# Four sequences written out instead of a loop, a last sequence without woven work, and fill matmuls in five parts

## The chip, the cores and the metric

The kernel runs on one core of a Trainium2 chip. The metric is the device time of one execution in microseconds (us): the median of three runs. The engines are TensorE (PE, with PEld for its weight loads), VectorE (DVE), ScalarE (ACT), GpSimd (POOL) and SyncE (SP), which here issues nearly all DMAs.

## The reference

Four independent sequences of 1024 tokens with 64 features go through five layers; each layer's result is computed from a layer norm of the running sum h, except the first.

```
h  = prelu((gamma * (q k^T)) v Wo + bo)            # token mixer, gamma is 1024 x 1024
h += attention with relative positions (4 heads)   # called B
h += causal attention (4 heads, rotary) + mixture of 8 SwiGLU experts, top 2   # C and M
h += cosine attention: row-wise top 64 of 1024 cosines, softmax, times values  # D
h += mixture of 8 GELU experts, top 2              # E
```

## The kernel before, in words

All data of one sequence stays in SBUF. A prologue loads the weights, splits them into a rounded part and a rest (a product is made of the two), and computes the token mixer of the first sequence. Then a loop on the device, `nc.Fori(0, B)`, runs four times over one body: each engine has its own instruction stream for it, written by hand, and the streams wait for each other with semaphores. At the end of the body all engines drain and meet at a barrier, POOL clears the semaphores, there is a second barrier, and each engine jumps back (line 840). The body runs B, C, M, D and E in this order.

The token mixer of the *next* sequence (called A) is woven into the body: its tokens are loaded after C, its query and key projections are made by TensorE between M and D (`project_tokens`, `round_tokens`, `split_queries`, `split_keys`), its values during D's start (`value_tokens`, `copy_values`), its gated 1024 x 1024 product during D's search (`retain_tokens` on TensorE, `gate_scores` on VectorE, two in each counting round), and its output projection and norm in the last rounds of E (`bring_mix`, `mix_out`, `rectified`, `first_normal`, which waits for a power computed on POOL). In the last sequence this work is done on a copy of the last tokens and its result is not used.

D looks for each row's 64 largest cosines with a threshold. COUNTS = 4 rounds count, for eight blocks of 128 rows, how many of 1024 entries reach the threshold: VectorE counts the first BY_VECTOR = 3 blocks (line 1782), ScalarE the other 5 (line 1413, a sum of signs), and VectorE then combines the counts (from line 1789 on) into the next threshold (line 1804), for which both engines wait. After that the entries next to the threshold are sorted out (lines 1419 to 1846), and a check decides with a branch of VectorE (`dve.If`, line 1855) between a fallback, which takes the maxima of each row eight at a time, and the plain cut (`only_chosen`, line 1852).

`keep_busy(n)` (line 1032) issues n matmuls of 128 x 512 whose result nobody reads. In C, 14 of them stand between the last projections and the scores. VectorE meanwhile makes the rotary embedding; each of its steps raises the semaphore C_rope, and the scores wait for C_rope 15 (line 1671's split of the keys). `AC.tensor` then writes scores, transposes and products of the causal attention (scores at lines 1120 and 1123, maxima at 1511, exponentials at 1295, transposes at 800).

SP loads the two tables of rotation for B at the head of the body (line 846), VectorE's first rotation (line 1604) needs both.

Of the kernel before, what the change touches and what calls it, by code (L numbers as in the profile page):

```python
# [35 lines left out]
E = 8  # L36
# [19 lines left out]
BY_VECTOR = 3  # L56
# [78 lines left out]
def build(nc, t, out):  # L135
    with ExitStack() as ctx:
# [590 lines left out]
        class Attend:  # L727
# [49 lines left out]
            def tensor(self, pe, scores, values, fix=None, prepare=None, make_values=None, after_scores=None):  # L777
                for kind, x, j in self.steps:
# [61 lines left out]
        with nc.Fori(0, B) as seq:  # L840
            with nc.Block() as block:  # L841

                @block.sync
                def _(sp):
# [40 lines left out]
                    for dst, src in ((region[:, LO], "m_lo"), (region[:, HI], "m_hi")):  # L885
# [25 lines left out]
                    sp.wait_ge(sem("A_mix_copied"), 2)  # L911
                    sp.wait_ge(sem("E_down"), NG + 1)
                    bring_mix(sp)
# [5 lines left out]
                    sp.wait_ge(sem("A_gate0"), 64)  # L919
                    sp.wait_ge(sem("A_gate1"), 64)  # L920
                    sp.wait_ge(sem("mix_loaded"), 16)
                    sp.wait_ge(sem("x_loaded"), 16)
                    sp.wait_ge(sem("result"), 1)
                    sp.dma_start(out[bass.ds(seq, 1)].rearrange("o (c p) d -> p (o c) d", p=P), h[:])\
# [3 lines left out]
                def _(pool):  # L928
# [12 lines left out]
                    for n in range(len(POWERS)):  # L941
# [54 lines left out]
                def _(pe):  # L996
# [130 lines left out]
                    keep_busy(14)  # L1127
# [84 lines left out]
                    value_tokens(pe)  # L1212
# [47 lines left out]
                    for n in range(2 * NG + SPLIT):  # L1260
# [6 lines left out]
                        if n in MIX_OUT_ROUNDS:  # L1267
# [10 lines left out]
                def _(act):  # L1278
# [114 lines left out]
                    round_tokens(act, next_tokens)  # L1393
# [7 lines left out]
                    copy_values(act)  # L1401
# [5 lines left out]
                    for k in range(COUNTS):  # L1407
                        act.wait_ge(sem("D_threshold"), k + 1)
                        for x in range(BY_VECTOR, NC):
                            turn = (NC - BY_VECTOR) * k + x - BY_VECTOR  # L1410
# [14 lines left out]
                    keep_mix(act)  # L1425
# [40 lines left out]
                def _(dve):  # L1466
# [276 lines left out]
                    power(v.tensor_tensor(bases[:, 1], bases[:, 1], total, ALU.mult), lambda dve: split_queries(dve, next_tokens))  # L1743
# [7 lines left out]
                    split_keys(dve, next_tokens)  # L1751
# [24 lines left out]
                    for k in range(COUNTS):  # L1776
                        now, after, of_now, of_before = threshold[k % 2], threshold[(k + 1) % 2], inverse[k % 2], inverse[(k + 1) % 2]
                        for n in range(BY_VECTOR):
                            turn = BY_VECTOR * k + n
# [8 lines left out]
                        dve.wait_ge(sem("D_counted"), BY_VECTOR * (k + 1))  # L1788
                        v.tensor_scalar(seen[:, 0:BY_VECTOR], count[:, 0:BY_VECTOR], float(LIFT), None, ALU.add)
                        dve.wait_ge(sem("D_signs"), (NC - BY_VECTOR) * (k + 1))  # L1790
# [256 lines left out]
```

## Time and profile before

| | |
|---|---|
| median of 3 runs | 2233.47 us (2231.4 to 2236.28) |
| profiled execution, its own time | 2233.54 us |
| span of the profile, first to last instruction | 2231.8 us |
| instructions | 23,080 |
| mean granted clock of TensorE | 0.842 of full speed |

Full speed of TensorE is 2.4 GHz; the granted clock is either 1.00 or 0.50 of it. Times in the views are counted from the first instruction of the profile; busy time is that of instructions that compute or move, and the idle time before one is put down to what released it.

### The profile page before, as it was taken

How to read it: one execution, taken by the hardware profiler on the slowest of the kernel's cores; microseconds unless marked ns; L12 is line 12 of the kernel's file. 1: busy time of each engine (PE TensorE's matmuls, PEld its weight loads, DVE VectorE, ACT ScalarE, POOL GpSimd, SP SyncE). 2: the span in 40 equal slices, each digit the busy share in tenths (PEclk: the TensorE clock that was granted, in tenths of full speed). 3: DMA queues.
4: the chain of work that ended last, by engine and by line, in shares of the span. 5: the costliest groups of instructions: out<-in, count | busy, mean ns of one | idle time of the engine just before them, and what ended most of it. 6: DMA issues, size and time to landing. Idle time of an engine off the chain costs nothing. (4 is left out here: it accounts for less than half of the span.)

```text
span 2231.8 us, 23080 instructions
## 1 busy us (share of the span) xinstructions
PE 1694.1 (76%) x7720; PEld 1216.4 (55%) x7720; DVE 1572.4 (70%) x2600; ACT 1184.3 (53%) x2057; POOL 491.6 (22%) x355
## 2 busy tenths in 40 slices
PE   4589877964859977974777987797386897888468
PEld 2368655623548755651545865564254785666145
DVE  5379675786568867668557967677746896766865
ACT  3147364474726636446463745456563572744646
POOL 5220001510640000421162000060154100033107
PEclk9779888787978979877887988988787897987778
DMA  7330200020041200003014020001103211000300
GB/s 284 96 93 12 85 1 5 19 108 15 6 110 48 78 15 1 5 21 111 10 45 111 12 88 1 5 19 57 66 5 91 66 47 47 1 5 20 113 10 10
DMA packets 35177, 108.49 MB, mean 49 GB/s; under 512 B 9275, under 2 KB 17789, under 8 KB 31566
## 3 DMA queue, kind: packets, MB, share of 16 engines
q1 hardware_dynamic: 33984, 103.79, 15.0%
q10 hardware_dynamic: 1053, 3.01, 0.4%
q8 instruction: 67, 1.10, 0.2%
q14 instruction: 73, 0.59, 0.1%
HBM read 71.73 MB, written 9.31 MB: 36 GB/s over the span
## 5 line engine op out<-in xcount | busy, mean ns | idle before, releaser
L829 DVE TENSOR_TENSOR probsT<-ring,probsT 128x512 fp32r<-128x512 f32 (+3 forms) x512 | 324.4, 638 | 112.8 <-ACT probsT L823 111.7
L823 ACT ACTIVATE probsT<-ring 128x512 fp32r<-128x512 f32 (+3 forms) x512 | 285.6, 558 | 200.9 <-PE ring L800 198.5
L800 PE MATMUL ring<-columns_sb,probs 128*128 128x128 f32 x1856 | 306.4, 286 | 84.5 <-ACT probs L1430 43.3
L937 POOL TENSOR_TENSOR probsT<-probs,probsT 128x512 fp32r<-128x512 f32 x224 | 291.6, 1302 | 194.3 <-ACT probsT L1282 177.6
L800 PEld LDWEIGHTS ring<-columns_sb,probs 128*128 128x128 f32 x1856 | 227.1, 146 | 172.0 <-DVE probsT L829 50.7
L1295 ACT ACTIVATE probs<-scores,nmax 128x1024 f32<-128x1024 f32 (+7 forms) x256 | 236.7, 925 | 74.5 <-DVE nmax L1511 73.4
L1511 DVE TENSOR_REDUCE nmax<-scores 128x1 f32<-128x1024 f32 (+7 forms) x256 | 252.5, 988 | 16.5 <-PE scores L1123 10.0
L501 POOL TENSOR_TENSOR st<-st,exponents 128x8 f32<-128x8 f32 (+1 forms) x25 | 51.2, 2047 | 851.8 <-DVE st L1505 691.9
L811 PE MATMUL context<-probsT,v_pad 128*128 128x512 f32 x448 | 199.9, 446 | 0.0
L1282 ACT ACTIVATE probsT<-probs 128x512 fp32r<-128x512 f32 x224 | 141.5, 632 | 89.2 <-PE context L1162 52.6
L814 PE MATMUL context<-probsT,v_pad 128*128 128x512 f32 x448 | 170.2, 380 | 0.7 <-DVE probsT L829 0.7
L1911 DVE TENSOR_TENSOR probs<-probs,ring 128x512 f32<-128x512 f32 x128 | 86.9, 686 | 85.9 <-PE ring L1151 56.4
L1012 PE MATMUL scores<-rounded,region 128*128 128x512 f32 x320 | 135.0, 422 | 9.3 <-DVE probs L1732 5.6
L1013 PE MATMUL scores<-rounded,region 128*128 128x512 f32 x320 | 131.7, 411 | 0.0
L1032 PE MATMUL ring<-k,posw_hi 128*128 128x512 f32 x352 | 128.0, 523 | 0.0
L1158 PE MATMUL context<-probsT,region 128*128 128x512 f32 x224 | 103.2, 461 | 26.1 <-POOL probsT L937 24.9
L1413 ACT ACTIVATE unread<-probs,cut 128x1024 f16<-128x1024 f32 x80 | 90.8, 1136 | 41.0 <-DVE cut L1804 24.9
L1120 PE MATMUL scores<-q_late,q 128*128 128x512 f32 (+1 forms) x192 | 75.4, 454 | 45.2 <-ACT probs L1295 23.8
L1032 PEld LDWEIGHTS ring<-k,posw_hi 128*128 128x128 f32 x352 | 89.5, 264 | 22.3
L400 PE MATMUL context<-a_retained,f_tok 128*64 128x512 f32 x128 | 69.6, 676 | 41.8 <-DVE a_retained L459 41.8
L1162 PE MATMUL context<-probsT,region 128*128 128x512 f32 x224 | 93.9, 419 | 0.0
L972 POOL MEMSET q_late<- 64x1024 f32 x4 | 3.8, 949 | 387.4 <-PE ring L1079 387.4
(369 smaller groups left out, 3740.1 us busy)
## 6 DMA issues: line engine op xcount, KB each, us to landing
region<-kept_m_hi SPq DMA_DIRECT2D x4, 2304.0 KB, 11.6
a_gate<-in_gateT SPq DMA_DIRECT2D x16, 512.0 KB, 3.4
halves<-in_gateT SPq DMA_DIRECT2D x16, 512.0 KB, 4.4
region<-kept_e_hi SPq DMA_DIRECT2D x4, 2048.0 KB, 9.3
region<-kept_m_lo SPq DMA_DIRECT2D x4, 1536.0 KB, 6.5
q_late<-q SPq DMA_DIRECT2D x16, 256.0 KB, 4.1
region<-kept_e_lo SPq DMA_DIRECT2D x4, 1024.0 KB, 4.7
region<-region SPq DMA_DIRECT2D x12, 256.0 KB, 4.5
```

Of the source, the lines that this page charges most:

```text
L800: ins = nc.tensor.transpose(R[k % 2][:, chunk(a)], probs[:, x % 2, a, chunk(j)], ident[:])
L811: nc.tensor.matmul(C[x % 2][:, w:HALF], values(x, j), probsT[:, 0, m % SPLIT, w:HALF], start=(x < 2 and j == 0), stop=False, skip_group_ch ...
L814: nc.tensor.matmul(C[x % 2][:, w:HALF], values(x, j), probsT[:, 1, m % SPLIT, w:HALF], start=False, stop=(x >= self.groups - 2 and j == last),
L823: nc.scalar.activation(probsT[:, 0, m % SPLIT, w:HALF], R[k % 2][:, w:HALF], ACT.Copy)\
L829: nc.vector.tensor_tensor(probsT[:, 1, m % SPLIT, w:HALF], R[k % 2][:, w:HALF], f(probsT[:, 0, m % SPLIT, w:HALF]), ALU.subtract).then_inc ...
L937: nc.gpsimd.tensor_tensor(probsT[:, 1, n % SPLIT, :], hidden[:, n % 3, :], f(probsT[:, 0, n % SPLIT, :]), ALU.subtract)\
L1012: mm(bank, hi, x_stack[:, half(j)], start=True, stop=False)
L1013: return mm(bank, lo, x_stack[:, half(j)], start=False, stop=True)
L1032: mm(R[1][:], posw_hi[:, 0, 0:P], k1[:, half(k % 2)], start=True, stop=True)
L1282: return fn(dst, src, ACT.Copy)
L1295: fn(probs[:, g % 2, a, 0:w], att.bank("S", x, 0)[:, 0:w], ACT.Exp, bias=nmax[:, x:x + 1], accum_out=rsum[:, x:x + 1])\
L1511: v.tensor_reduce(nmax[:, n:n + 1], att.bank("S", n, 0)[:, 0:width], X, ALU.max, negate=True)\
```

## The change

The loop becomes a Python loop, so that the body is written out four times, with constants in place of the loop's registers. The last sequence (`more` false) drops the woven mixer: no tokens, gate rows or mixer output are loaded, none of the functions named above is called, POOL makes one power less, and the expert weights of E are loaded as soon as M has ended. In its counting rounds VectorE counts 4 blocks and ScalarE 4. In all four sequences the 14 fill matmuls ahead of the causal attention's scores become five times four, behind C_rope 10, 11, 12, 13 and 14.

```diff
-BY_VECTOR = 3
+BY_VECTOR = {True: 3, False: 4}
...
-                        if m == 0 and self.name == "D":
+                        if m == 0 and self.name == "D" and self.woven:
                             pe.wait_ge(sem("A_mix_copied"), 2)
...
-        with nc.Fori(0, B) as seq:
+        for seq in range(B):
+            AD.woven = more = seq < B - 1
+            by_vector_rows = BY_VECTOR[more]
             with nc.Block() as block:
...
-                    sp.wait_ge(sem("C_out"), 1)
-                    sp.dma_start(fm2[0:D, :], t["xT"][bass.ds(seq + 1, 1)].rearrange("o d t -> (o d) t"))\
-                      .then_inc(sem("x_loaded"), 16)
+                    if more:
+                        sp.wait_ge(sem("C_out"), 1)
+                        sp.dma_start(fm2[0:D, :], t["xT"][seq + 1:seq + 2].rearrange("o d t -> (o d) t"))\
+                          .then_inc(sem("x_loaded"), 16)
...
-                    for s in range(NC):
-                        if s >= 2:
-                            sp.wait_ge(sem("A_gated"), s - 1)
-                        load_gate(sp, next_tokens, s)
-                    sp.wait_ge(sem("A_gated"), NC)
-                    sp.wait_ge(sem("A_products"), NC)
+                    if more:
+                        for s in range(NC):
+                            if s >= 2:
+                                sp.wait_ge(sem("A_gated"), s - 1)
+                            load_gate(sp, next_tokens, s)
+                        sp.wait_ge(sem("A_gated"), NC)
+                        sp.wait_ge(sem("A_products"), NC)
...
-                    for n in range(len(POWERS)):
+                    for n in range(len(POWERS) if more else GELU_POWER + 1):
...
                     pe.wait_ge(sem("padded"), 7)
-                    keep_busy(14)
+                    for n in range(10, 15):
+                        pe.wait_ge(sem("C_rope"), n)
+                        keep_busy(4)
                     pe.wait_ge(sem("C_rope"), 15)
...
-                    pe.wait_ge(sem("x_loaded"), 16)
-                    project_tokens(pe, "q", [C[j][:] for j in range(2)])
-                    project_tokens(pe, "k", [S[1][:, half(j)] for j in range(2)])
+                    if more:
+                        pe.wait_ge(sem("x_loaded"), 16)
+                        project_tokens(pe, "q", [C[j][:] for j in range(2)])
+                        project_tokens(pe, "k", [S[1][:, half(j)] for j in range(2)])
...
-                        retain_tokens(pe, next_tokens, "A_gated")
+                        if more:
+                            retain_tokens(pe, next_tokens, "A_gated")
...
-                        for n in range(BY_VECTOR):
-                            turn = BY_VECTOR * k + n
+                        for n in range(by_vector_rows):
+                            turn = by_vector_rows * k + n
...
-                        for s in range(2 * k, 2 * k + 2):
-                            gate_scores(dve, next_tokens, s)
+                        if more:
+                            for s in range(2 * k, 2 * k + 2):
+                                gate_scores(dve, next_tokens, s)
...
-                    step(v.tensor_scalar(shift, shift, -1.0 / D, None, ALU.mult))
-                    step(centered())
-                    squares_of(xc[:])
-                    power(first_base(), lambda dve: experts_half("E", 1))
-                    step(first_normal())
+                    if more:
+                        step(v.tensor_scalar(shift, shift, -1.0 / D, None, ALU.mult))
+                        step(centered())
+                        squares_of(xc[:])
+                        power(first_base(), lambda dve: experts_half("E", 1))
+                        step(first_normal())
+                    else:
+                        experts_half("E", 1)
                     experts_sum("E").then_inc(sem("result"), 1)
```

`value_tokens`, `copy_values`, `round_tokens`, `keep_mix`, `split_queries`, `split_keys`, `bring_mix`, `mix_out` and the three steps of the mixer's norm in E's last rounds are put behind `if more` in the same way.

## Rows read from the trace of the kernel before

**Rows 1.** The page, busy time of each engine (us, share, instructions)

```profile
PE 1694.1 (76%) x7720; PEld 1216.4 (55%) x7720; DVE 1572.4 (70%) x2600; ACT 1184.3 (53%) x2057; POOL 491.6 (22%) x355
```

**Rows 2.** TensorE sequencer's branch (ns: shortest/median/longest, first and last start)

```profile
L840 PEldq COMPARE_BRANCH  x4: 79/3536/3845, 627.0 to 2230.8; - x4
```

**Rows 3.** Timeline, entry into the first sequence

```profile
93.52 0.95 POOL L944 MEMSET ones_stack<- 2x1024 f32 x1 [4.67 <-POOLq L719]
...
93.62 1.88 PE L1018 MATMUL scores<-columns_sb,sq 128*64 128x128 f32 x8 [11.33 <-PEq L719]
93.98 0.43 SPq L846 DMA_DIRECT2D turn_sin<-in_rot_sin  x1
...
100.38 1.23 DVE L1604 TENSOR_TENSOR q_turn<-scores,turn_cos 128x1024 f32<-128x1024 f32 x1 [1.29 <-PE scores L1043]
```

**Rows 4.** Timeline, entry into the second sequence

```profile
627.14 0.94 POOL L944 MEMSET ones_stack<- 2x1024 f32 x1 [4.13 <-POOLq L1938]
...
630.65 1.91 PE L1018 MATMUL scores<-columns_sb,sq 128*64 128x128 f32 x8 [7.48 <-issue]
```

**Rows 5.** SP's loads of the two rotation tables (L846), issue to landing

```profile
DMA to landing us min/median/max: 3.4/5.2/7.3
```

**Rows 6.** Timeline of TensorE before the causal attention's scores, first sequence

```profile
273.95 3.44 PE L1032 MATMUL ring<-k,posw_hi 128*128 128x512 f32 x14
282.32 0.47 PE L1120 MATMUL scores<-q_late,q 128*128 128x128 f32 x1 [4.92 <-DVE q_late L1671]
```

**Rows 7.** Stretches: length, busy us (x) PE, PEld, DVE, ACT, POOL, PEclk, DMA

```profile
282.30:286.30 4.00, 2.12 (x7) 1.43 (x7) 2.90 (x8) 0.92 (x4) 0.00 (x0) 0.50 0.01 2
286.30:296.40 10.10, 9.06 (x30) 5.67 (x29) 7.03 (x11) 6.82 (x15) 0.00 (x0) 0.50 0.01 2
350.50:354.50 4.00, 2.42 (x16) 1.78 (x15) 3.16 (x7) 1.54 (x4) 0.00 (x0) 1.00 0.00 0
354.60:358.60 4.00, 3.13 (x15) 3.13 (x15) 0.78 (x2) 0.00 (x0) 0.00 (x0) 0.50 0.00 0
1364.90:1369.00 4.10, 2.72 (x14) 1.53 (x13) 2.93 (x5) 3.16 (x8) 0.00 (x0) 1.00 0.01 4
```

**Rows 8.** Timeline of ScalarE, exponentials of the first and the third sequence

```profile
293.31 1.01 ACT L1295 ACTIVATE probs<-scores,nmax 128x896 f32<-128x896 f32 x1 [0.31 <-DVE nmax L1511]
...
295.48 1.11 ACT L1295 ACTIVATE probs<-scores,nmax 128x1024 f32<-128x1024 f32 x1
...
1365.94 1.01 ACT L1295 ACTIVATE probs<-scores,nmax 128x896 f32<-128x896 f32 x1 [0.35 <-DVE nmax L1511]
...
1367.47 1.11 ACT L1295 ACTIVATE probs<-scores,nmax 128x1024 f32<-128x1024 f32 x1 [0.26 <-DVE nmax L1511]
```

**Rows 9.** ScalarE's counting passes; VectorE in the first two counting rounds

```profile
L1413 ACT ACTIVATE unread<-probs,cut x80: 1132/1133/1149, 461.9 to 2094.4; 128x1024 f16<-128x1024 f32 x80
...
2066.32 1.28 DVE L1782 TENSOR_SCALAR_CACHE_REDUCE unread<-probs,cut 128x1024 f16<-128x1024 f32 x1
...
2072.26 0.16 DVE L1789 TENSOR_SCALAR cut<-cut 128x3 f32<-128x3 f32 x1
...
2079.02 1.23 DVE L459 TENSOR_TENSOR a_retained<-scores,halves 128x1024 f32<-128x1024 f32 x1 [0.67 <-PE scores L392]
```

**Rows 10.** Timeline, the last operations

```profile
2226.40 0.69 PE L1170 MATMUL scores<-columns_sb,halves 64*128 64x64 f32 x4 [0.79 <-DVE halves L1581]
2226.94 0.69 DVE L505 TENSOR_TENSOR sq<-xc,st 128x512 f32<-128x512 f32 x1 [0.60 <-POOL st L501]
2227.67 0.69 DVE L1586 TENSOR_TENSOR h<-h,scores 128x512 f32<-128x512 f32 x1
```

**Rows 11.** Timeline of TensorE, start of the last cosine attention

```profile
2033.46 3.62 PE L372 MATMUL scores<-fm,projections_sb 65*128 65x512 f32 x4
2038.18 1.91 PE L1018 MATMUL scores<-columns_sb,f_tok 128*64 128x128 f32 x8 [1.10 <-DVE f_tok L1508]
```

**Rows 12.** The page's group of L1852 (busy, mean ns, idle before, releaser)

```profile
L1852 DVE SCALAR_TENSOR_TENSOR probs<-probs,cut 128x1024 f32<-128x1024 f32 x32 | 39.6, 1278 | 13.1 <-issue 13.1
```

More of the change, by code:

```diff
@@ L1218, in every_row @@
                         pe.wait_ge(AD.s("scores_used"), NC)
-                        retain_tokens(pe, next_tokens, "A_gated")
+                        if more:
+                            retain_tokens(pe, next_tokens, "A_gated")
                         pe.wait_ge(sem("D_ok"), 1)
@@ L1266, in _ @@
                             down("E", n - SPLIT, NG, e_down)
-                        if n in MIX_OUT_ROUNDS:
+                        if more and n in MIX_OUT_ROUNDS:
                             if n == MIX_OUT_ROUNDS[0]:
@@ L1392, in _ @@
                     experts_sum("M", NQ)
-                    round_tokens(act, next_tokens)
+                    if more:
+                        round_tokens(act, next_tokens)
                     act.wait_ge(sem("x_turned"), 4)
@@ L1400, in _ @@
                     copy(d_hi, S[0][:]).then_inc(sem("D_unit_hi"), 1)
-                    copy_values(act)
+                    if more:
+                        copy_values(act)
                     for x in range(NC):
@@ L1408, in _ @@
                         act.wait_ge(sem("D_threshold"), k + 1)
-                        for x in range(BY_VECTOR, NC):
-                            turn = (NC - BY_VECTOR) * k + x - BY_VECTOR
+                        for x in range(by_vector_rows, NC):
+                            turn = (NC - by_vector_rows) * k + x - by_vector_rows
                             if turn >= 3:
@@ L1423, in _ @@
                             fn(apart_far[BY_POOL.index(n)], apart[n], ACT.Relu, scale=-FAR).then_inc(sem("D_apart"), 1)
-                    keep_mix(act)
+                    if more:
+                        keep_mix(act)
                     def sparse_exp(x):
@@ L1742, in _ @@
                     step(v.reciprocal(bases[:, 1], bases[:, 0]))
-                    power(v.tensor_tensor(bases[:, 1], bases[:, 1], total, ALU.mult), lambda dve: split_queries(dve, next_tokens))
+                    power(v.tensor_tensor(bases[:, 1], bases[:, 1], total, ALU.mult), (lambda dve: split_queries(dve, next_tokens)) if more else None)
                     scaled(f_tok[:], xc[:], roots[:, 0]).then_inc(sem("normalised"), 1)
@@ L1750, in _ @@
                         scaled(twice[:, :, r, :], xc[:], unit).then_inc(sem("D_unit_x"), 1)
-                    split_keys(dve, next_tokens)
+                    if more:
+                        split_keys(dve, next_tokens)
                     dve.wait_ge(sem("D_v_hi"), 1)
@@ L1783, in _ @@
                                             ALU.is_ge, ALU.add, accum_out=count[:, n:n + 1]).then_inc(sem("D_counted"), 1)
-                        for s in range(2 * k, 2 * k + 2):
-                            gate_scores(dve, next_tokens, s)
+                        if more:
+                            for s in range(2 * k, 2 * k + 2):
+                                gate_scores(dve, next_tokens, s)
                         if k == 0:
                             before_step(v.tensor_scalar(rate, deviation, -SLOPE, None, ALU.mult))
-                        dve.wait_ge(sem("D_counted"), BY_VECTOR * (k + 1))
-                        v.tensor_scalar(seen[:, 0:BY_VECTOR], count[:, 0:BY_VECTOR], float(LIFT), None, ALU.add)
-                        dve.wait_ge(sem("D_signs"), (NC - BY_VECTOR) * (k + 1))
-                        step(v.tensor_scalar(seen[:, BY_VECTOR:NC], count[:, BY_VECTOR:NC], -0.5, T / 2.0 + LIFT,
+                        dve.wait_ge(sem("D_counted"), by_vector_rows * (k + 1))
+                        v.tensor_scalar(seen[:, 0:by_vector_rows], count[:, 0:by_vector_rows], float(LIFT), None, ALU.add)
+                        dve.wait_ge(sem("D_signs"), (NC - by_vector_rows) * (k + 1))
+                        step(v.tensor_scalar(seen[:, by_vector_rows:NC], count[:, by_vector_rows:NC], -0.5, T / 2.0 + LIFT,
                                              ALU.mult, ALU.add))
```

25 lines of the change are left out of this document (13 added, 12 removed).

## Prediction

> **What bounds the kernel now.** I read the shares of the engines first: TensorE is busy for 76% of the span and no engine is full [rows 1]. So no single engine sets the time; it is a chain that changes engine from stage to stage, and each part of the change has to be priced at its own place. I then looked at the four places that the diff touches: the jump between two sequences (the sequencer's own instructions and the timeline), the start of the causal attention's scores (timeline of TensorE, then the granted clock by stretch), the counting rounds of the last sequence, and its last microseconds.
>
> At the jump the reader is to see two entries into the same code. The first sequence is entered from above, without a jump: POOL's first memset starts at 93.52 and TensorE's transposes at 93.62, 0.10 us apart [rows 3]. The second is entered by the loop's jump: memset 627.14, transposes 630.65, 3.51 us apart [rows 4]. The sequencer's row says where that time goes: of TensorE's four branches the shortest took 79 ns (the fall through at the end), the longest 3,845, the median 3,536 [rows 2]. POOL, with few instructions in the loop, jumps at the same moment and goes on at once.
>
> **The change, part by part.**
>
> *Four sequences written out.* The three taken branches of TensorE go. With four values the median is the mean of the middle two, so these two make 2 x 3.536 = 7.07; with the 3.845 that is 10.92 us, less three times the 0.08 of a branch that is not taken: 10.7 us. Nothing hides it: every later step of the sequence begins with these transposes. What is late next? Vector's first rotation (L1604) needs both rotation tables, which SP loads after the same barrier. In the first sequence it starts 6.40 us after the issue of the second table (93.98 to 100.38 [rows 3]); landings take up to 7.3 us, 5.2 at the median of both tables [rows 5]. Once the stall is gone this load is the nearest rival for the start, and a wait of 0 to 0.9 us can show up at each of three sequences. I take the middle, 0.45, so 1.35 in all. Gain 10.7 - 1.35 = **9.3 us**; bounds 8.0 and 10.7. The register arithmetic of the loop and of SP's addresses also goes, but I leave it out of the sum.
>
> *Fill at the scores in five parts.* Fourteen matmuls run back to back from 273.95 for 3.44 us, and then TensorE stands idle for 4.92 us until the first scores at 282.32 [rows 6]. After the change twenty run in five fours, each behind one more step of the rotation, the last behind C_rope 14. Four cost 4 x 3.44/14 = 1.0 us at the higher clock level, so they end well ahead of the scores even at twice that; a loss is excluded. The idle time just before the scores shrinks to an estimated 1.5 us (vector's last split and rounding on scalar lie between), so TensorE should reach them at 2.4 GHz and not at 1.2 as now (granted clock 0.50 in both stretches after 282.3 [rows 7]). How long would that last? From 282.3 to 286.3 TensorE is busy for only 2.12 us of 4.00, and at the higher level the same seven matmuls would fill less of it. In 350.5 to 354.5 it was busy 2.42 of 4.00 at the higher level, and the clock was at the lower one right after [rows 7]. So I expect the clock to fall a few microseconds into the scores anyway: the fill moves the fall from before the scores to behind their first steps. What is won is a quicker third and fourth block of scores (behind the first two, vector still has the split of the values to do before their maxima). The 2.12 us of four blocks would halve at the higher level, 1.06 less; of that I count a third, as only the third block stands in scalar's and vector's way: 0.35 us a sequence, 4 x 0.35 = 1.4, with a clock that may rise earlier again **1.5 us**. Below stands 0. Above: two exponentials of the same place lie 2.17 us apart in the first sequence (293.31 to 295.48, lower level) and 1.53 in the third (1365.94 to 1367.47) [rows 8], where the clock is up from 1364.9 on [rows 7], 1.0 us ahead of the first of them; in the first sequence it is still down at 296.4, 3.1 us behind it. So a rise at least 4.1 us earlier bought 0.64 us, 0.15 us per us; over some 11 us of lower clock, from the third block to 296.4, that makes 1.7 a sequence, 6.8 us in all, if the clock holds throughout.
>
> *Last sequence without the woven mixer, four counting passes on each engine.* In a counting round scalar makes five passes, 1,133 ns each, and vector three passes and two gate products. The first round runs from 2066.32 to 2072.26, where the combining begins: 5.94 us for five passes on either engine, 1.19 each; in the second the last product waits 0.67 us more for TensorE's scores of the mixer [rows 9]. With four and four and no products vector needs 4 x 1.19 = 4.75 plus about 0.3 until the last count has landed, scalar 4 x 1.13 + 0.19 = 4.7. So a round is 0.9 us shorter; four rounds and the 0.67 make **4.3 us**. Bounds: 3.7 (0.75 a round) and 5.4 (1.19 a round). Nothing else has to be ready in those rounds.
>
> The other removed pieces of the mixer cost nothing where they stand. The query and key projections end at 2037.08, and the transposes behind them wait for vector's normalised rows until 2038.18 [rows 11]; taking the projections away moves nothing, unless that margin of 1.1 us is gone elsewhere. The value products, of the projections' order (3.6 us), run while scalar and vector split the unit rows. Scalar's two copies of the mixer's result, at most two passes of 1.1, stand where scalar waits for the end of the search; vector's part of the mixer's output in the last expert rounds, three passes of 0.7 as L505 [rows 10], lies under POOL's chain of subtractions. None of these covers is touched. The expert weights are loaded earlier, which nobody waits for.
>
> *The tail.* The last sum (L1586) starts at 2227.67 behind the mixer's normalising product (2226.94, waiting for POOL's power). TensorE's transposes are out at 2227.09 [rows 10]. Without that product the sum follows them: **0.55 us** (0.3 to 0.7).
>
> Sum: 9.3 + 1.5 + 4.3 + 0.55 = 15.65 us. The profiled execution took 2233.54 us (span 2231.8 and 1.7 around it), 0.07 from the median of 2233.47. 2233.54 - 15.65 = **2217.9 us**. All bounds at their worse end give 8.0 + 0 + 3.7 + 0.3 = 12.0 (2221.5), at their better end 10.7 + 6.8 + 5.4 + 0.7 = 23.6 (2209.9). The three timed runs differ by 4.9 us among themselves, which I read as the two clock levels falling differently each time; that adds 2.5 on each side.
>
> **The rivals.**
>
> *The fill holds the clock up.* Speaks for it: idle time before the scores falls from 4.92 to about 1.5. Against: TensorE's small share in 282.3 to 286.3. It gives 2217.9 - (6.8 - 1.5) = 2212.6.
>
> *The search's own jump gets cheaper.* Vector stands idle for 13.1 us in four times, 3.3 each, before L1852, with nothing to wait for ("issue") [rows 12]: it jumps over the body of the fallback there. At the loop's end POOL jumps too and begins 3.5 us ahead of TensorE [rows 4], so a jump can be nearly free. If the cost depends on where the code lies, written-out code moves it, differently for each sequence. If two of four become cheap, 6.4 us more go: 2211.5; all four, 2205. Against: in the loop it came four times out of four, and the change doesn't shorten the jump. The Trainium skill (Runtime: NRT & Kernel Launch, Instruction fetch mechanics) says that a taken branch whose target lies outside the current two-page window has to fetch the target page first; by that rule POOL and TensorE at the loop's end agree (a short body stays within, a long one doesn't), and the position of the search's jump within a page would decide its cost in each copy.
>
> *The stall does not go with the jump.* The engines still stop at two barriers between sequences, and the code behind may have to be fetched there too. Then 9.3 us are lost: 2227.2. Against: the first sequence's start also follows a barrier and shows 0.10 us [rows 3].
>
> *Slower: the fallback of the search runs.* If one row's check fails in the last sequence, vector makes 8 x 8 x 2 full-width passes and 8 more; with L1852's 1,278 ns [rows 12] as nearest row that is 136 x 1.28 = 174 us: about 2390. It decides from the first failing row on. Against: who counts a block doesn't change what is counted, unless a value equals the threshold.
>
> **How the numbers follow.** Forecast as summed 0.66; fill holds 0.12; cheaper jumps 0.10; stall stays 0.09; fallback 0.02; the clock eating up the gain in all runs 0.01. The forecast's own range with the 2.5 is 2208 to 2224. The range 2206 to 2226 takes in the fill's rival and half of the jumps'; what is left out is the stall's rival, the fallback and most of the case of more than two cheap jumps. No change means within 0.2%, 4.5 us, about what a measurement of this kernel can tell: 2229.0 to 2237.9. The stall's rival with poor clocks reaches into it: 0.07. Slower: fallback and clock, 0.03. Faster: 0.90.
>
> **What the profile after would show.** No branch of 3.5 us; transposes 0.1 us behind POOL's memset in all four sequences; L1604 waiting for a DMA in some. Granted clock 1.00 at the first scores of the causal attention, lower again soon. Rounds of 5.0 us up to the combining in the last sequence only. L1586 straight behind the transposes. Wrong would be: memset and transposes still 3.5 us apart, the clock at 1.00 until the first transposes of probabilities, an idle time before L1852 that differs between sequences.

## The result, and the profile after

The changed kernel takes 2204.6 us at the median (2199.7 to 2216.5, four runs) against 2232.4 (2231.2 to 2236.3, four runs) for the kernel before: a ratio of 0.988, 95% interval 0.9836 to 0.9925. That is 27.8 us where 15.65 were forecast, and it lies 1.4 us below the stated range. The profiled execution took 2200.8 us (span 2199.0), 32.8 us less than that of before.

First the page of the changed kernel: its span, and the row that answers to [rows 1].

```profile
span 2199.0 us, 22797 instructions
...
PE 1667.6 (76%) x7640; PEld 1203.6 (55%) x7640; DVE 1560.1 (71%) x2588; ACT 1172.9 (53%) x2042; POOL 489.4 (22%) x354
```

Shares are what they were; the time went from waits. The entry into the second sequence, from the timeline of the changed kernel, answers to [rows 4]:

```profile
617.54 0.94 POOL L950 MEMSET ones_stack<- 2x1024 f32 x1 [3.59 <-POOLq L1957]
...
617.58 1.89 PE L1024 MATMUL scores<-columns_sb,sq 128*64 128x128 f32 x8 [3.46 <-PEq L1957]
617.93 0.42 SPq L848 DMA_DIRECT2D turn_sin<-in_rot_sin  x1
...
625.58 1.23 DVE L1618 TENSOR_TENSOR q_turn<-scores,turn_cos 128x1024 f32<-128x1024 f32 x1 [2.53 <-DMA turn_sin<-in_rot_sin]
```

Memset and transposes are 0.04 us apart, not 3.51. The first rotation now waits for its table, as the prediction said it might.

The first scores of the causal attention, timeline of TensorE, and stretches of granted clock (the columns of [rows 7]); these answer to [rows 6, 7]:

```profile
270.68 6.02 PE L1038 MATMUL ring<-k,posw_hi 128*128 128x512 f32 x20 [0.85 <-DVE work L1702]
277.90 0.33 PE L1126 MATMUL scores<-q_late,q 128*128 128x128 f32 x1 [1.21 <-DVE q_late L1685]
```

```profile
278.70:282.70 4.00, 1.49 (x4) 0.79 (x4) 2.79 (x9) 1.34 (x5) 0.00 (x0) 0.50 0.00 0
282.70:295.80 13.10, 12.12 (x45) 8.92 (x46) 7.44 (x12) 8.20 (x20) 0.00 (x0) 0.50 0.01 2
349.80:353.80 4.00, 1.84 (x17) 1.66 (x15) 2.02 (x4) 0.00 (x0) 0.00 (x0) 1.00 0.00 0
353.80:357.20 3.40, 3.40 (x10) 2.70 (x10) 2.24 (x4) 0.00 (x0) 0.43 (x1) 0.50 0.23 77
357.20:364.00 6.80, 4.28 (x29) 3.29 (x28) 1.91 (x2) 2.11 (x2) 2.17 (x2) 1.00 0.00 0
```

The idle time before the scores fell from 4.92 to 1.21 us, the scores begin at the higher level, and 0.8 us later the clock is at 0.50 until 295.8 (in sequences 2 and 4 it falls some 4 us behind the first scores). What was not foreseen stands in the last two rows: at the head of the experts' stage M the clock is low for 3.4 us only. In the kernel before that stretch lasted 13.7 in three of the four sequences:

```profile
354.50:368.20 13.70, 11.49 (x38) 8.82 (x38) 3.90 (x8) 2.11 (x2) 2.59 (x2) 0.50 0.06 19
```

Counting rounds of the last sequence and the last operations, timeline of the changed kernel (against [rows 9, 10]):

```profile
2042.40 1.28 DVE L1797 TENSOR_SCALAR_CACHE_REDUCE unread<-probs,cut 128x1024 f16<-128x1024 f32 x1
...
2047.32 0.17 DVE L1805 TENSOR_SCALAR cut<-cut 128x4 f32<-128x4 f32 x1
...
2194.51 0.69 PE L1178 MATMUL scores<-columns_sb,halves 64*128 64x64 f32 x4 [0.79 <-DVE halves L1595]
2195.23 0.69 DVE L1600 TENSOR_TENSOR h<-h,scores 128x512 f32<-128x512 f32 x1 [0.78 <-PE scores L1178]
```

A round takes 4.92 us up to its combining instead of 5.94, and the final sum follows the transposes directly.

Now the jump over the search's fallback: the group of the sparse rows (by lines, columns of [rows 12]) and the timeline of VectorE in sequences 1 and 2.

```profile
L1868 DVE SCALAR_TENSOR_TENSOR probs<-probs,cut 128x1024 f32<-128x1024 f32 x32 | 39.6, 1279 | 8.8 <-issue 6.9 <-DVE repeat L1864 1.9
```

```profile
507.53 0.15 DVE L1864 TENSOR_SCALAR repeat<-scores 1x1 int32<-1x1 f32 x1 [0.28 <-PE scores L1232]
511.17 2.48 DVE L1868 SCALAR_TENSOR_TENSOR probs<-probs,cut 128x1024 f32<-128x1024 f32 x2 [3.50 <-issue]
...
1036.74 0.14 DVE L1864 TENSOR_SCALAR repeat<-scores 1x1 int32<-1x1 f32 x1 [0.28 <-PE scores L1232]
1037.84 2.48 DVE L1868 SCALAR_TENSOR_TENSOR probs<-probs,cut 128x1024 f32<-128x1024 f32 x2 [0.96 <-DVE repeat L1864]
```

The flag is the 1x1 `repeat` that the branch tests, a sparse row one pass of `only_chosen`. From the flag's end to the first sparse row the first sequence needs 3.50 us and the second 0.96, in the same code written twice. The fourth is like the second, the third like the first. Before, all four were dear [rows 12]. This is the idle time "that differs between sequences" which the prediction named as a sign that it is wrong.

By stage, from starts of the same instructions in both traces (us for sequences 1 to 4; lines of before):

```
                                     before                          after                       won
head of the program                  93.52                           90.32                       3.2
last sum L1586 to POOL's L944          -   3.37   3.32   3.32          -   2.83   2.82   2.83    1.5
L944 to first step L1593             4.35   7.80   8.07   7.63       4.29   4.29   4.29   4.29  10.7
L1593 to first rotation L1604        2.51   2.52   2.50   2.51       2.51   3.75   3.39   3.39  -3.0
L1604 to causal attention L1657    161.90 160.85 161.62 161.37     160.73 161.63 161.67 161.92  -0.2
L1657 to end of M L1734            157.35 157.33 153.11 157.38     155.16 154.48 155.05 154.69   5.8
L1734 to search L1771               40.18  40.28  40.20  40.23      39.70  40.39  40.30  40.31   0.2
search to sparse rows L1852         58.66  58.30  58.29  58.25      58.46  55.76  58.12  51.52   9.6
sparse rows to last sum L1586      105.30 105.18 105.25 105.21     103.54 105.84 103.52 103.44   4.6
```

### The profile page after: what moved, and what is told of

Its sections match the earlier page's. It is cut to its first block and busy times, and to the rows that moved or that the text cites. A ratio compares the mean times of both kernels' runs of the same rounds, so it can differ in the third digit from the quotient of the medians.

```text
span 2199.0 us, 22797 instructions
## 1 busy us (share of the span) xinstructions
PE 1667.6 (76%) x7640; PEld 1203.6 (55%) x7640; DVE 1560.1 (71%) x2588; ACT 1172.9 (53%) x2042; POOL 489.4 (22%) x354
## 3 DMA queue, kind: packets, MB, share of 16 engines
q1 hardware_dynamic: 32672, 99.07, 14.6%
## 5 line engine op out<-in xcount | busy, mean ns | idle before, releaser
L800 PE MATMUL ring<-columns_sb,probs 128*128 128x128 f32 x1856 | 313.2, 291 | 77.9 <-ACT probs L1444 39.0
L800 PEld LDWEIGHTS ring<-columns_sb,probs 128*128 128x128 f32 x1856 | 232.4, 149 | 164.1 <-DVE probsT L829 46.6
L1525 DVE TENSOR_REDUCE nmax<-scores 128x1 f32<-128x1024 f32 (+7 forms) x256 | 252.4, 987 | 16.5 <-PE scores L1129 10.2
L1426 ACT ACTIVATE unread<-probs,cut 128x1024 f16<-128x1024 f32 x76 | 86.3, 1137 | 40.0 <-DVE cut L1820 23.8
L814 PEld LDWEIGHTS context<-probsT,v_pad 128*128 128x128 f32 x448 | 88.2, 197 | 3.9 <-DVE probsT L829 3.6
```

The costliest lines, as they stand in the source:

```text
L800: ins = nc.tensor.transpose(R[k % 2][:, chunk(a)], probs[:, x % 2, a, chunk(j)], ident[:])
L814: nc.tensor.matmul(C[x % 2][:, w:HALF], values(x, j), probsT[:, 1, m % SPLIT, w:HALF], start=False, stop=(x >= self.groups - 2 and j == last),
L1525: v.tensor_reduce(nmax[:, n:n + 1], att.bank("S", n, 0)[:, 0:width], X, ALU.max, negate=True)\
```

## Experiments

All times are medians; each group of kernels shared its runs of the kernel before.

**The change again, and parts of it undone.** Kernel as_is is the changed kernel unaltered.

> The changed kernel itself, unaltered, with a second profile: which parts of the 32.7 us between the two profiled executions come back. Theory (separate gains: the boundary, the counting rounds, a cheaper jump ahead of the sparse rows in sequences 2 and 4, a higher clock at M): 2200 to 2210 us; the idle time before the first sparse row is again about 3.5 us in sequences 1 and 3 and under 1.2 us in 2 and 4, since code does not move between executions. Rival (the second half of the gain was the luck of one execution): 2212 to 2220 us, and the idle times before the sparse rows change places.

Measured: 2204.45 us, ratio 0.9871 (0.9851 to 0.989). The flag-to-row times are 3.48, 0.97, 3.30, 0.95: they belong to the code. The head of the program is back at 94.58, so its 3.2 us was that one execution's. The waits for the rotation table came to 0.2 us here, 3.0 in the first profile; over the eleven profiles of written-out kernels in this study they average 1.3. The theory holds, as far as it goes; 2212 to 2220 us, the rival's time, did not come.

Kernel fill_once:

```diff
-  for n in range(10, 15):
-      pe.wait_ge(sem("C_rope"), n)
-      keep_busy(4)
+  keep_busy(14)
```

> The changed kernel with the causal attention's fill in one piece again, as before; all else stays. Theory (the five parts shorten the stretch at the lower clock at M's first rounds, 13.7 us of it in three sequences before and 3.4 us now): slower than the unaltered changed kernel of this call by 4 to 10 us, and the 13.7 us stretch is back in at least two sequences. Rival (the fill does nothing, the clock's stretches fall where the start of a sequence puts them): within 2 us of it.

Measured: 2206.09 us (0.9882; 0.9861 to 0.9904), 1.6 us above as_is with overlapping intervals. The long low stretch at M came back in one sequence of four; L1657 to the end of M took 154.68, 157.26, 154.97 and 154.88. So three sequences have a quick M without the five parts: the rival is nearer. Still the fill is not without effect: in fill_once's sequence 2 and in as_is's sequence 2 the clock rose almost equally late (6.8 and 6.9 us after L1657), and these take 157.26 and 154.21; whether two sequences can show that is taken up under "The rest".

Kernel count_3_5:

```diff
-BY_VECTOR = {True: 3, False: 4}
+BY_VECTOR = {True: 3, False: 3}
```

> The changed kernel with three counting passes on VectorE and five on ScalarE in the last sequence too; the mixer stays out of it. Theory (the split gives the time): 4.7 us slower than the unaltered changed kernel (1.17, 1.66, 0.94 and 0.94 us in the four rounds between the two profiles). Rival (the time comes from the mixer's two gate scores that left VectorE's rounds, not from the split): under 1.5 us slower.

Measured: 2208.53 us (0.9892; 0.9871 to 0.9913), 4.1 above as_is. In the profiles the search of sequence 4 takes 54.72 us here, 51.50 in as_is: 3.2 from the split. Its sequence 2, also with a cheap jump, takes 55.78: 1.1 more from the mixer's products. The theory put both on the split. The intervals of the two medians overlap; it is the 3.2 us in the profile that exclude the rival.

Kernel loop_five_fills is the kernel before with the five parts of fill_once's diff, the other way round.

> The kernel before, its loop kept, with only the causal attention's fill in five parts. Theory (the fill raises the clock at M): 4 to 10 us faster than the kernel before, 2222 to 2228 us. Rival (the fill does nothing): within 2 us of the kernel before. The prediction put 1.5 us on this edit.

Measured: 2227.53 against 2233.35, 0.9973 (0.9959 to 0.9987), 5.8 us faster. In its profile M is quick in two sequences (155.01 and 154.95, against 157.03 and 156.66), and the last row of the table sinks to 103.63 in two. In the loop the five parts are worth 3 to 9 us, on the written-out code nothing that the runs could separate from 0.

Kernel written_out_only keeps the fill of fourteen, three counting passes and the mixer everywhere:

```diff
-  with nc.Fori(0, B) as seq:
+  for seq in range(B):
+      AD.woven = more = True
```

> The four sequences written out, and nothing else of the change: one fill of fourteen, three and five counting passes everywhere, the mixer woven into all four (the last one prepares tokens that nobody reads, as the loop did). Theory (boundary 12.2 us less 0 to 3 us at the rotation tables, two cheap jumps at 2.4 us, and 0 to 5 us where the clock's low stretches fall differently at M): 2212 to 2219 us. Rival (the prediction's sum, with 9.3 us for the boundary alone): 2222 to 2225 us.

Measured: 2215.27 us, 0.9919 (0.9902 to 0.9936), 18.9 below before's 2234.2. The rival, the prediction's own sum for this edit, is out. L944 to L1593 is 4.29 in every sequence, and flag to row 3.78, 0.97, 3.42, 0.95 us. So the cheap jumps come with writing out alone.

**What makes the jump cheap.** Both kernels below add only waits that are satisfied already, behind the first subtractions of the weights:

```diff
  dve.wait_ge(sem("weights_hi"), i + 1)
  nc.vector.tensor_tensor(lo, src, f(hi), ALU.subtract)...
+ for _ in range(64):
+     dve.wait_ge(sem("weights_hi"), i + 1)
```

(the same in a second loop behind it; each loop runs twice, which makes 256 waits, and the trace shows 128 instructions of VectorE for them).

> The changed kernel with 128 more instructions of VectorE's sequencer (waits on a semaphore that is already there), put behind the four first subtractions of the weights, where VectorE is busy for over 2 us each and its sequencer idle. No work is added or moved; only the place in VectorE's program of everything behind is 128 instructions later. Theory (the jump over the fallback of the exact search costs about 3 us where its target lies in another block of 256 instructions than the jump itself, and next to nothing where both lie in one): the pattern turns round, so that the first sparse row waits 2.4 to 3.5 us for the jump in sequences 2 and 4 and under 0.6 us in 1 and 3, and the time stays within 2 us of the changed kernel's. Rival (the cheap jumps belong to the sequences 2 and 4 themselves, through what ran ahead of them): 1 and 3 keep the 3.5 us.

> The kernel before, loop and all, with the same 128 waits ahead of the loop. Its jump stands at one place for all four sequences, 169 instructions after a multiple of 256 counted from the first one in the trace, so that it now falls at 41 with its target near 180. Theory (place decides): 4 times 2.4 to 3.0 us faster than the kernel before, 2221 to 2224 us, idle before the first sparse row under 0.6 us in every sequence. Rival (a jump in a loop always fetches): no change, within 2 us of the kernel before.

Measured: 2206.34 us (0.9874; 0.9855 to 0.9893), flag to row 3.54, 0.98, 3.25, 0.95: not turned round. In the loop 2233.55 (1.0001; 0.999 to 1.0012) and 3.58, 3.47, 3.21, 3.20. The theory fell in both; the rivals stood for the time being. The next pair put 128 such waits inside every sequence, where VectorE idles:

```diff
+ for _ in range(104):
+     dve.wait_ge(own, 1)
  dve.wait_ge(sem("D_v_hi"), 1)
```

(and 80 ahead of the squares, 72 ahead of M).

> The changed kernel with 128 instructions of VectorE's sequencer (waits on a semaphore that is long there) inside every sequence, ahead of the search, in three places where VectorE idles 2.3 to 4.4 us. Theory (what counts is the number of instructions since the last jump that had to fetch: 616 and 1508 of them, 104 and 228 over a multiple of 256 ... 1646 less 139 counted from the landing, were dear, 735 to 754 cheap): each sequence's jump now lies 128 further, about where the cheap ones lay, and all four cost under 1 us from the flag's end to the first sparse row; 0 to 4 us faster than the changed kernel, as the added waits may cost 1 us a sequence. Rival 1 (the parity of the sequence decides, whatever stands between): 3.3 to 3.5 us stay in sequences 1 and 3. Rival 2 (the place counted from the program's start): shifts of 128, 256, 384 and 512, so sequences 1 and 3 change sides and 2 and 4 don't.

> The kernel before with the same 128 waits inside the loop's body. Theory (distance from the last fetching jump, here the loop's own back branch: 613 instructions were dear in every sequence, 741 lie where 735 to 754 were cheap): the first sparse row follows the flag within 1 us in all four sequences, and the kernel is 6 to 10 us faster than before. Rival (every jump in a loop fetches): 3.2 to 3.5 us stay, and the time is 0 to 4 us longer than before for the added waits.

Measured: 2215.11 us (0.9918; 0.9905 to 0.993) with 3.69, 0.99, 3.38, 0.95, and 2232.01 (1.0002; 0.9987 to 1.0017) with 3.50, 3.35, 3.20, 3.41. Both theories fell. The first kernel is also some 9 us slower than jump_shifted (of another group), where 0 to 4 us faster than the changed kernel was expected: from L1657 to the end of M, a stretch that holds 72 of the waits, its profile takes 156.66 to 157.24 us in all four sequences. Only the parity of the sequence was left, or something that a shift of 128 cannot show. I had counted the fallback as 139 instructions; in the built program the jump is 204 long, because each of its 64 replacements is two instructions. Counted there, the changed kernel's jumps stand at 692, 1657, 2622 and 3576: over multiples of 128 at 52, 121, 62 and 120, dear, cheap, dear, cheap. A shift of 128 moves nothing in that count. So 64 and 32 were tried:

> The changed kernel with 64 waits of VectorE's sequencer ahead of the four sequences (behind the four subtractions of the weights, as before). The jumps then stand at 756, 1721, 2686 and 3640 of the program, 116, 57, 126 and 56 over multiples of 128. Theory (the place within 128 instructions decides): the pattern turns round, sequences 1 and 3 cost under 1 us from the flag's end to the first sparse row and 2 and 4 cost 3.2 to 3.7 us; time within 3 us of the changed kernel. Rival (the parity of the sequence decides): 1 and 3 stay at 3.3 to 3.7 us.

> The kernel before with the same 64 waits ahead of its loop. The jump moves from 55 to 119 over a multiple of 128, near the 120 and 121 that were cheap. Theory (place within 128): under 1 us from the flag to the first sparse row in every sequence, four times 2.3 us, 8 to 10 us faster than before, 2223 to 2226 us. Rival (a jump in a loop always fetches; parity): within 2 us of the kernel before.

> The kernel before with 32 such waits ahead of its loop: the jump at 87 over a multiple of 128, between the places seen dear (52 to 62) and cheap (116 to 121). Theory: either all four are cheap (8 to 10 us faster, the price changes between 62 and 87) or all four dear (within 2 us, it changes between 87 and 116); a mixture in one run would speak against the place. Rival (parity): dear.

> The changed kernel with 64 such waits inside every sequence, ahead of the search where VectorE idles over 3 us: the jumps at 116, 121, 126 and 120 over multiples of 128. Theory (place within 128): under 1 us in all four sequences, where 128 waits in the same places left 1 and 3 dear; 2 to 5 us faster than the changed kernel, less what the waits themselves cost (0 to 2 us). Rival (parity): 1 and 3 stay dear, 0 to 2 us slower.

Measured, with all the jumps (place over a multiple of 128; us from the flag's end to the first sparse row, sequences 1 to 4):

```
kernel                     place              us                     median, ratio (95% interval)
before                     55                 3.51 3.23 3.18 3.19
loop_jump_shifted          55                 3.58 3.47 3.21 3.20   2233.55  1.0001 (0.9990 to 1.0012)
loop_shift_32_ahead        87                 1.22 0.96 0.94 0.94   2217.77  0.9935 (0.9919 to 0.9950)
loop_shift_64_ahead        119                1.21 0.96 0.97 0.95   2218.54  0.9942 (0.9927 to 0.9957)
as_is                      52 121 62 120      3.48 0.97 3.30 0.95   2204.45  0.9871 (0.9851 to 0.9890)
jump_shifted               52 121 62 120      3.54 0.98 3.25 0.95   2206.34  0.9874 (0.9855 to 0.9893)
shift_64_ahead             116 57 126 56      1.22 3.54 0.96 3.21   2208.86  0.9898 (0.9882 to 0.9915)
shift_64_inside            116 121 126 120    1.22 0.94 0.93 0.94   2201.24  0.9860 (0.9842 to 0.9879)
```

The pattern turns round with 64 and parity is out. In time, shift_64_inside with four cheap jumps lies 7.6 us below shift_64_ahead with two, in the same group and with intervals apart; the jumps account for 4.9 of it. The two loops with a shift are 13.9 and 14.6 us faster than before, where the theory had 8 to 10: their jumps account for some 9, and what is beyond that is taken up under "The rest". One more place is on record: the fourth jump of written_out_only stands 3 over a multiple of 128, 11 instructions behind that of as_is, and is cheap at 0.95 us.

Two rows of the timeline of shift_64_ahead, sequence 2, and two of loop_shift_32_ahead, sequence 1, show both prices on the other side:

```profile
1038.09 0.15 DVE L1868 TENSOR_SCALAR repeat<-scores 1x1 int32<-1x1 f32 x1 [0.28 <-PE scores L1236]
1041.78 2.48 DVE L1872 SCALAR_TENSOR_TENSOR probs<-probs,cut 128x1024 f32<-128x1024 f32 x2 [3.54 <-issue]
```

```profile
515.10 0.15 DVE L1852 TENSOR_SCALAR repeat<-scores 1x1 int32<-1x1 f32 x1 [0.28 <-PE scores L1225]
516.46 3.68 DVE L1856 SCALAR_TENSOR_TENSOR probs<-probs,cut 128x1024 f32<-128x1024 f32 x3 [1.22 <-issue]
```

The group rows of loop_shift_64_ahead say it for a whole kernel, 13.1 us of idle [rows 12] against

```profile
L1856 DVE SCALAR_TENSOR_TENSOR probs<-probs,cut 128x1024 f32<-128x1024 f32 x32 | 39.6, 1277 | 4.1 <-DVE repeat L1852 2.9 <-issue 1.2
```

**The price itself, and a faster version.** Kernel jump_inverted exchanges the two branches, loop_jump_inverted does so in the kernel before:

```diff
- with dve.If(dve.value_load(repeat[0:1, 0:1]) != 0):
-     ...fallback...
- with dve.Else():
-     for n in range(SPARSE_FIRST):
-         only_chosen(n)
+ with dve.If(dve.value_load(repeat[0:1, 0:1]) == 0):
+     for n in range(SPARSE_FIRST):
+         only_chosen(n)
+ with dve.Else():
+     ...fallback...
```

> The changed kernel with the two branches of the exact search exchanged: the five sparse rows that are always run here stand first, the fallback behind them, so that the jump over the fallback comes after the five rows are issued (6.2 us of work) and not ahead of them. Theory (the jump's fetch costs the time where VectorE has nothing issued): in sequences 1 and 3 the first sparse row starts within 0.6 us, and the fetch hides behind the fifth row and the 1.8 us that VectorE then waits for ScalarE anyway; 4 to 6 us faster than the changed kernel, 2198 to 2201 us. Rival (the stall only moves to the end of the five rows): within 1.5 us of the changed kernel.

> The kernel before with nothing changed but the two branches of the exact search exchanged (the five rows first, the fallback behind them, the jump after the five rows). Theory (the jump's fetch hides behind the fifth row and the wait for ScalarE that follows): 4 times 2.7 us, 10 to 12 us faster than before, 2222 to 2224 us. Rival (a gain that is given back in the rest of the sparse attention): within 3 us of the kernel before.

Measured: 2201.22 us, 0.9846 (0.9828 to 0.9865), 5.1 below jump_shifted, which does the changed kernel's work in the same group (the two intervals just overlap); and 2217.86 against 2233.76, 0.9932 (0.9913 to 0.9951). Timeline of jump_inverted, sequence 1:

```profile
511.60 0.15 DVE L1864 TENSOR_SCALAR repeat<-scores 1x1 int32<-1x1 f32 x1 [0.28 <-PE scores L1232]
512.50 6.07 DVE L1868 SCALAR_TENSOR_TENSOR probs<-probs,cut 128x1024 f32<-128x1024 f32 x5 [0.75 <-DVE repeat L1864]
520.39 0.69 DVE L829 TENSOR_TENSOR probsT<-ring,probsT 128x512 fp32r<-128x512 f32 x1 [1.82 <-ACT probsT L823]
```

The first row comes 0.75 us behind the flag, and the instruction behind the jump waits 1.82 us for ScalarE, exactly as before: what the jump costs is hidden. In the loop the jumps account for 4 x 2.7 = 11 of 15.9 us.

Kernel inverted_full_fill adds three fill products to each of the five parts:

```diff
-      keep_busy(4)
+      keep_busy(7)
```

> The changed kernel with the branches exchanged and seven fill products instead of four in each of the five parts, 35 in all, which take the whole of the 8.4 us ahead of the causal attention's first scores. Theory of the prediction's rival (fill without a gap holds the clock through the first scores): the low stretch that starts 21 to 24 us after the first rotation begins later or stays out, and 2 to 6 us are won on the kernel with exchanged branches. Rival (the fill only moves where the clock falls, and full parts make the first scores late): first scores 0.2 to 1 us later in each sequence, and the time is within 2 us of it or up to 4 us longer.

Measured: 2202.43 us, 0.9864 (0.9848 to 0.988), 1.2 above jump_inverted, which was in another group. In sequences 1 and 2 of its profile the low stretch is shorter (30.2 to 37.1 and 24.5 to 28.0 us after L1657), in 3 and 4 it runs from 24 to 37.7 as without. The first scores start 21.09 us after L1657, 1.04 later than in jump_inverted, but the first exponential is at 22.45 in both, so nothing behind them is late. A full fill does not hold the clock reliably, and the time does not show it.

**The rest.** What these prices leave over was put to two kernels that repeat one idle operation of the search:

```diff
  step(v.tensor_scalar(above, above, 0.0, None, ALU.is_gt))
+ step(v.tensor_scalar(above, above, 0.0, None, ALU.is_gt))
  ...
```

> The kernel before with one small operation of VectorE ahead of the search's flag (8 columns, on the path of the sequence, 0.20 us each time with its wait) done three times more, to no effect on the values: each sequence is 0.6 us longer, 2.4 us in all, and the jump stays at a dear place. Theory (the length of the sequence decides where the low stretches of the clock fall, and before's is a bad one): the experts' stage M, which took 157.3 us in three of the four sequences before, takes 155 or less in at least two; the time is between 4 us less and 1 us more than the kernel before. Rival (the clock is nothing to do with it): 2 to 3 us more, M as before.

> The same with the operation done six times more: each sequence 1.2 us longer, 4.8 us in all. Theory: M at 155 us or less in at least two sequences, and the time less than 2.5 us above the kernel before. Rival: 4 to 6 us more, M as before.

Measured: 2233.24 (0.9992; 0.9977 to 1.0008) and 2236.29 (1.0006; 0.999 to 1.0021) against 2233.82. L1657 to the end of M took 157.38, 157.44, 156.50, 157.27 and 157.36, 155.25, 156.71, 156.76. The times fit the theory (the second one barely, and the rival's 4 us are still in its interval) and M does not, which was the mechanism it named. It is not shown.

What the traces do show is that M's time goes with the granted clock. Eighteen of the twenty profiles have no waits added between L1657 and the end of M. In 41 of their 72 sequences the first low stretch at the head of M lasted 3.4 us, and L1657 to the end of M took 152.3 to 155.3 us; in 27 it lasted 13.7 or 20.5 us, and they took 156.5 to 157.7; in four it lasted 6.8 or 10.2 us, and they took 154.5 to 156.2. Which it is goes with the moment after L1657 at which the clock comes back to 1.00, and that moment lies ahead of the fill, which begins 10.8 us after L1657 or later. The seventeen profiles with either fill of the diff, sorted by it (us from L1657 to the end of M, number of sequences in brackets):

```
clock back at 1.00          fill in one piece        fill in five fours
4.44 to 6.06 us             152.3 to 155.8  (7)      154.7           (1)
6.16 to 6.73                156.2 to 157.3  (9)      156.7 to 157.0  (7)
6.76 to 6.99                157.0 to 157.4  (9)      154.2 to 154.8  (8)
7.08 to 7.12                157.2 to 157.4  (2)      157.7           (1)
7.21 to 7.50                154.7 to 155.3  (9)      154.7 to 155.2 (15)
```

So the five parts take 2.7 us off a sequence of the third row and nothing that shows off the others; the pair 157.26 and 154.21 above is of that row, and so are three sequences of the kernel before. The rows were drawn after the fact and no run sets the moment: what puts it where it is stays open.

## Why the prediction missed

The step that failed is the one that costed **the search's own jump** at nothing: "in the loop it came four times out of four, and the change doesn't shorten the jump". It did not have to shorten it, and four passes through one copy say nothing of another place. In the loop all four sequences run one copy, which stands at a dear place; four copies stand at four places, and two of these are cheap, for 2.4 us each (3.30 to 3.48 against 0.96), 4.8 together. The rival that said so, 2211.5 for two of four, had a chance of 0.10 and a price of 3.2 us a jump, as if a cheap one left nothing of the idle time (0.96 stays), though the profile before held a cheap jump and a dear one at one moment, POOL's and TensorE's at the end of the loop [rows 2, 4]. The page that the prediction cited (the Trainium skill, Runtime: NRT & Kernel Launch, Instruction fetch mechanics) has the target's place in the window of pages decide, and the runs agree that place decides. The Trainium skill counts a block there as 256 instructions; here shifts of 128 changed no price and shifts of 64 did, so that the measured pattern repeats with 128, and the measurement decides. That an instruction fetch is what the idle time consists of is the Trainium skill's reading; the traces show the idle time and its dependence on the place.

A second step failed with it: the clock was given 2.5 us on each side, and the stretch from L1657 to the end of M alone moved by 6. Had either of the two gains stayed out, the time would lie inside the range (2204.6 + 4.8 = 2209.4; 2204.6 + 6.1 = 2210.7).

The other terms, one by one:

- **Boundary, 9.3 us.** The stall went as said: 10.7. The wait for the rotation table, put at 1.35, averages 1.3. Left out was the loop's end itself: from the last sum to POOL's memset 3.32 to 3.37 us became 2.83, 1.5 in all. So 10.9, just above the upper bound of 10.7.
- **Fill, 1.5 us (0 to 6.8).** The number came near by luck: 1.6 (not distinguishable from 0) on the written-out code, 5.8 in the loop. The place was wrong: the clock did begin the scores at 1.00 and fall soon after, but the last exponential of the causal attention came 82.2 us after L1657 in sequence 1, later than the 81.1 of before, so nothing was won there. What the five parts can give, they give at M, in sequences of the third row of the table under "The rest".
- **Counting, 4.3 us.** 4.4 (55.90 to 51.50 between two sequences of as_is), of which 1.1 is the mixer's products. Right.
- **Tail, 0.55 us.** From the transposes to the last sum 1.27 us became 0.72. Right. The other pieces of the mixer cost nothing that shows: from the sparse rows to the last sum the written-out kernels take 104.0 us on average in ten last sequences without the mixer and 104.6 in 34 sequences with it, and that is the tail's 0.55.

With 10.9, 1.6, 4.4, 0.55 and 4.8 the runs price 22.2 of the 28 us. Some 6 us are not priced. They lie from L1657 to the end of M (6.1 between before's profile and that of as_is, the fill's share included) and in the last stage, 3.4, where the low stretches of the clock fall otherwise; the kernels with cheap jumps in the loop gain 5 more than their jumps too. At M they go with the granted clock (low for 13.7 us at its head in three sequences of before, for 3.4 in three and 6.8 in one of as_is); why the clock falls otherwise there stays open. A better placed sequence length was my explanation, and the last two kernels did not bear it out. One kernel's own runs lie up to 17 us apart.

## What to carry to other kernels

An idle time that a profile ascribes to "issue" behind a branch can belong to the place of the code, as it did here: any edit ahead of it, even one that only adds waits, can take it away or bring it, so price it in both states, and put the path that always runs in front of the one that is skipped. To test for a place, shift by several amounts, among them less than the suspected period: a shift by the period itself looks like a refutation. Where a clock changes level a few microseconds earlier or later in each sequence, compare many sequences and not one execution.

## What the runs showed of the hardware that was not expected

A taken jump over 204 instructions of VectorE costs about 0.5 us from the branch to the first operation when it stands 87 to 126 or 3 instructions over a multiple of 128, counted from the first instruction of VectorE's program, and 2.7 to 3.1 us at 52 to 62; the branch record itself shows 0.07 us either way. Thirty-two instructions that wait for what is there already, ahead of the loop, made a kernel of 2232.4 us 14.6 us faster, some 9 of it at the jumps. The granted clock's low stretch at the head of M lasted 13.7 us or 3.4 us in sequences that execute the same instructions, and the stretch from L1657 to the end of M was 4.2 us shorter with it inside the kernel before (153.11 against 157.33 to 157.38).
